# A new order of issue in the attention stage: outputs and turned maxima behind the first keys and scores, batch work last

### Which lines change?

Within a step the items are put in another order. For the steps up to -2 the normalize item goes from the head to the end. For the others the projection goes to the head, then come the first keys, normalize, the first scores, outputs, turns, the other scores and keys, and the batch work stands at the end.

```
         if v < -1:
-            return normal + work + sum(S, [])
-        return (normal + S[0] + N[0] + S[1] + N[1] + turns + N[2] + S[2] + N[3] + S[3] + work + outputs + S[4] + N[4] + S[5] +
-                N[5] + project)
+            return work + sum(S, []) + normal
+        return (project + N[0] + normal + S[0] + outputs + turns + S[1] + N[1] + N[2] + S[2] + N[3] + S[3] + N[4] +
+                S[4] + N[5] + S[5] + work)
```

### What did one profiled run look like?

How to read it: one execution, slowest core, us unless ns; L and a number is a source line. 1 busy time by engine, 2 the same in 40 slices (tenths; PEclk the granted TensorE clock), 3 DMA queues, 4 the chain that set the end, 5 groups by cost and what they waited for, 6 DMA issues and landing times. The chain is left out here.

```text
span 856.0 us, 15881 instructions
## 1 busy us (share of the span) xinstructions
PE 766.5 (90%) x6126; PEld 669.7 (78%) x6126; DVE 445.2 (52%) x848; ACT 370.0 (43%) x611; POOL 310.7 (36%) x363
## 2 busy tenths in 40 slices
PE   5789999999999988878788887866799999999997
PEld 3469999999999975555555554444699999999997
DVE  7755444634553037566666576256554446345530
ACT  4215445534553111555554556423154455345531
POOL 3164454455413361141321122201644544554133
PEclk9999999999999996989999999898999999999999
DMA  9434554254322242221022010052345543543222
GB/s 331 115 98 114 140 139 114 60 150 128 93 55 26 26 160 88 77 77 73 7 77 101 21 59 28 20 179 53 95 111 144 139 111 65 150 127 92 58 25 25
DMA packets 60070, 80.27 MB, mean 94 GB/s; under 512 B 11140, under 2 KB 46980, under 8 KB 59988
## 3 DMA queue, kind: packets, MB, share of 16 engines
q1 hardware_dynamic: 44660, 60.35, 21.0%
q0 software_dynamic: 15360, 19.23, 12.3%
HBM read 51.72 MB, written 19.01 MB: 83 GB/s over the span
## 5 line engine op out<-in xcount | busy, mean ns | idle before, releaser
L610 DVE SCALAR_TENSOR_TENSOR first_h_lo<-first_ps_h,first_h_hi 128x320 fp32r<-128x320 f32 x128 | 62.9, 492 | 104.5 <-ACT first_h_hi L469 104.5
L610 DVE SCALAR_TENSOR_TENSOR second_h_lo<-second_ps_h,second_h_hi 128x320 fp32r<-128x320 f32 x128 | 62.9, 492 | 104.5 <-ACT second_h_hi L469 104.5
L386 POOL DMA_INDIRECT after_first<-first_scaled,first_add_now x40 | 69.4, 1734 | 115.7 <-ACT first_scaled L462 113.2
L386 POOL DMA_INDIRECT out_dram<-second_scaled,second_add_now x40 | 69.2, 1729 | 115.7 <-ACT second_scaled L462 113.2
L1104 DVE TENSOR_REDUCE at_maxima<-at_ps_front 128x4 f32<-128x512 f32 (+2 forms) x96 | 96.3, 1038 | 15.6 <-PE at_ps_front L1232 15.3
L986 POOL TENSOR_SCALAR_AFFINE_SELECT at_probs<-at_probs 128x512 f32<-128x512 f32 x64 | 39.9, 635 | 172.6 <-ACT at_probs L1044 171.7
L1044 ACT ACTIVATE at_probs<-at_ps_keys 128x768 f32<-128x768 f32 (+1 forms) x96 | 81.9, 877 | 25.1 <-PE at_ps_keys L1263 23.0
L721 PE MATMUL first_ps_o<-first_w_hi,first_h_hi 128*128 128x256 f32 x320 | 91.2, 285 | 0.0
L721 PE MATMUL second_ps_o<-second_w_hi,second_h_hi 128*128 128x256 f32 x320 | 91.2, 285 | 0.0
L721 PE MATMUL first_ps_o<-first_w_lo,first_h_hi 128*128 128x256 f32 x320 | 90.0, 281 | 0.0
L721 PE MATMUL second_ps_o<-second_w_lo,second_h_hi 128*128 128x256 f32 x320 | 90.0, 281 | 0.0
(11 more groups left out here) (271 smaller groups left out, 1755.4 us busy)
## 6 DMA issues: line engine op xcount, KB each, us to landing
first_w_raw<-in_L_ffn_w_dram SPq DMA_DIRECT2D x16, 1024.0 KB, 8.5
second_w_raw<-in_L_ffn_w_dram SPq DMA_DIRECT2D x16, 1024.0 KB, 6.7
at_q_stack<-at_pre_hi SPq DMA_DIRECT2D x16, 256.0 KB, 2.4
at_k_stack<-at_pre_hi SPq DMA_DIRECT2D x16, 256.0 KB, 2.5
x<-_attn_hidden_states_dram SPq DMA_DIRECT2D x4, 512.0 KB, 5.7
normed_rows<-first_xn SPq DMA_DIRECT2D x4, 512.0 KB, 6.5
x<-after_first SPq DMA_DIRECT2D x4, 512.0 KB, 6.1
at_q_stack<-at_pre_lo SPq DMA_DIRECT2D x8, 256.0 KB, 2.6
```

Of the source, the lines that this page charges most:

```text
L386: pool.indirect_dma_start(sum_rows, bass.IndirectOffsetOnAxis(ap=add_now[par][:, s:s + 1], axis=0), scaled[par][:, s, :], None, bounds_che ...
L610: v.scalar_tensor_tensor(h_lo[:, f, a * HALF:(a + 1) * HALF], ps_h[:, f % 2, a, 0:HALF], 0.0, h_hi[:, f, a * HALF:(a + 1) * HALF].bitcast( ...
```

### How fast was the old version?

| | |
|---|---|
| median of 3 runs | 858.06 us (857.02 to 858.62) |
| the profiled execution | 857.71 us |
| its span | 856.0 us |
| attention stage in the span | from about 308 to 567 us |
| PE busy in the span | 766.5 us, 90% |
| DVE, ACT, POOL busy | 445.2, 370.0 and 310.7 us |

### What did the forecast say?

No engine is full: a chain through two pairs of front banks sets the attention step. 22.55 + 8.5 - 1.45 = 29.6 us, less 8 for the clock, is 21.6 off 858.06: 836.5 us, range 826 to 849.

### Did it help?

Change in run time: -2.6%.

The changed kernel takes 837.87 us (median of 4 runs, 835.34 to 837.97) against 858.34 (4 runs); the ratio is 0.9742, 95% interval 0.9722 to 0.9763. The forecast was 836.5. A repeat on another occasion gave 838.13 and 0.9745. The profiled run has a span of 836.2 us, 19.8 less than before.

A forecast was written before the change was run, and what follows sets the result against it.

The forecast's parts named there:

- The plain step: Attention step with only batch work (W): reductions and negation lie beside W and outputs, 11.85 us instead of 13.3.
- the other kinds: Steps with rows 9.95 us, heads 13.5, heads and project 16.4; without batch work 8.65, with heads 10.3, before no scores 8.4.
- The sum from outputs 1 to 14: Attention steps between these outputs items: together 154.45 us against 177.0, a gain of 22.55.
- Normalize and project hidden: VectorE's work for both in attention steps gets cover: normalize costs 0, project is hidden by half a microsecond.
- Ahead of it: Before outputs 1: step 0's batch work starts at about 348.0, 2.1 us lost; first outputs end 8.5 us earlier.
- Behind it: Steps 14 and 15, paced by exponentials: 18.25 us after outputs 14 instead of 16.8, so 1.45 lost.
- The clock: TensorE's granted clock in the attention stage: 5 us off for four dips with heads, 3 for the tail.
- The 3 us for the tail: Allowance for low clock at the end of the attention stage, whose work stays thin.
- Rival A: The clock stays up through the attention stage, the full 29.6 us are gained: 828.5 us; chance 0.17.
- B: Only the long pauses at normalize and project go, plain steps stay near 13.3: gain 10, 848 us; chance 0.20.
- C: N0 at the step's head waits for inserted maxima (max_in); 5.3 us late per step gives 866 us; chance 0.05.
- D: The clock drops in nearly every attention step and eats the whole gain: 858 us; chance 0.06.

The follow-up runs named there:

- e8: The changed kernel with 20 empty matmuls of 256 columns at the end of the stage, where TensorE waits: 836.66 us, ratio 0.9748.
- e9: The changed kernel with normalize first in steps up to -2, 20 empty matmuls at the stage's end and 4 before scores items of units 0 and 1: 829.72 us.
- e1: The changed kernel with normalize back at the head in steps up to -2, as before the change: 835.96 us, ratio 0.9729.

### Why was the prediction right?

**The plain step: right.** Worked out 11.85, measured 12.3; before 13.3. The order of events is the one described. Two terms were too small: S1's reduction starts 0.8 us after its issue and not 0.6, since S1 is wider than the item that I took the row from, and N0 and S0 take 0.84 and not 0.6; W and outputs came out at 3.03 and 2.88. That is nearly 0.5 us in a plain step; the other kinds came out between 0.1 less and 0.4 more than put.

**The sum from outputs 1 to 14: worked out 154.45 at full clock, measured 157.7 at full clock.** It is 3.3 us too small. The other kinds were 10.25 for 9.95, 13.65 for 13.5, 16.45 for 16.4, 9.06, 10.52, 8.26 for 8.65, 10.3, 8.4.

**Normalize and project hidden: right.** No pause stands behind either; moving normalize alone gave 3.5 and 3.8 us a time, where 3.1 was put.

**Ahead of it: right in kind.** First scores to outputs 1 gained 7.1 and not 8.5. The 1.85 us that normalize costs in its new place (worked out 2.1) are already off. In the repeat, whose first scores stand where they did before, the batch work of step 0 starts at 349.07 and not at 348.0, which is most of the difference.

**Behind it: right at full clock.** 18.06 for 18.25. Four other kernels with the same order there took 19.6 to 19.7, with a drop of the clock between outputs 14 and 15.

**The clock: the term that was mis-sized.** I took off 5 us for four drops in steps with heads, whose first stretch I took to be thin, 4 us of TensorE's work in 7.1. The trace has 5.2 busy in 7.0 there and no drop; others of the same order have one, which costs 0.9 or 2.5 us. The 3 us for the tail I had meant for steps 14 and 15, where the trace has 1.00; 1.5 us were lost in the last projection and 1.3 in the next phase, neither shown to be the edit's. That these come to about 3 is luck. Too much taken off here and too little counted per step (3.3) nearly cancel: with the dips the stretch was put at 22.55 - 5 = 17.55 us of gain and gave 19.3. Against that stand 1.4 us less at the start and the 2.5 ahead of the first scores, so that the span fell by 19.8 where 21.6 was forecast. The mechanism and the steps carried the forecast; that the time came within 1.4 us of 836.5 is partly luck: had the clock dropped four times as put, nothing would have stood against the 3.3 us of the steps. Rival A was nearer for the clock, and still the time was not A's, because of the steps.

**The rivals.** B is refuted by the 12.3 us. C: no wait on max_in stands in the trace (its sum for 5.3 us gives 867 and not 866). D: the clock over the stage rose from 0.93 to 1.00. The rule from the Trainium skill (TensorE: Matmul & The Clock Gate, "A second HAM failure mode: psum-queue depth-cycling") was not borne out as a rule for each step: TensorE still pauses twice in a plain step, 0.37 and 0.53 us, at 1.00.

Left open: what decides in which of the thin stretches the clock drops in one execution and not in another; it wasn't tried. The empty matmuls at the start were not run alone.

### What carries over to other kernels?

Where two engines trade through a ring of two banks, look at what each does beside the other's long items: here two long items of TensorE side by side left VectorE idle, and the same two apart hid its work. Count the step as a chain from one long item to the next, with each short item's own time on the engine as well as its waits, since an item moved out of a pause begins to cost. And test such a gain by making the hidden work cheap in both kernels: if the difference goes, it was that work.

### What did the runs show of the hardware?

- The same stretch of the same instructions (outputs 4 to 5 in the changed order) took 13.65, 14.5 and 16.1 us, at a granted clock of 1.00, 0.88 and 0.79 over it (after, e8 and the repeat). A gain of 2 us in one place can vanish in the median in this way.
- With 4 empty matmuls of 256 columns (0.54 us) ahead of each of eight scores items, where TensorE waited, the clock was 1.00 from the first scores to outputs 1 where it was 0.78 without them (e9 and e1, both with normalize first), and the stretch took 28.9 us instead of 30.7.
- TensorE kept 1.00 for 165 us with 0.90 of it busy, in waits of at most 1.0 us.
